# Splitting both end planes of a winograd convolution into rounded parts, with a moved seed and a moved exponential

## The chip, the cores and the metric

One core of one Trainium2 chip runs the whole program. The metric is device time in microseconds, the median of three runs.

## What is computed

A sequence of eight layers over 32 images of 128 channels and 28 x 28 pixels. Cut to what matters:

```python
for idx in range(8):
    x = relu(conv3x3(x, conv_w[idx]) + conv_b[idx])        # 128 -> 128 channels, SAME
    seq = x.mean((-2, -1))
    ht, ct = dsu(seq, ht, ct)                              # small gated cell
    if idx != 0:
        hx, cx = ht[0], ct[0]                              # of image 0 only
        k = k * dsu(k, hx, cx);  v = v * dsu(v.mean((-2, -1)), hx, cx)
        w = softmax(q . k / sqrt(128));  x = x + sum_t w[t] * v[t]
    k, v = append(k, q), append(v, x)                      # q = mean of the relu's output
return x
```

Every later layer of an image thus blends all its earlier layers' outputs, and each layer's factors need the state of image 0 of the same layer.

## The kernel before

**Tasks and slots.** One task is one image in one layer, 256 in all. `plan` (L56) lays them out in slots, mostly one task a slot: 258 slots, of which 36 and 253 hold none. A layer of an image comes at least five slots after its layer before. Image 0 (`leads`) goes first, at slots 0, 5, 10 to 35; its tasks from layer 1 on are `late`: TensorE begins them only after the ends of the task before. `HIST` is the number of rows of 784 pixels that hold the outputs of earlier layers; the last `SCRATCH_ROWS` of them serve as scratch for weight preparation until slot 23. If the plan finds no task whose rows will fit, a slot stays empty.

**The convolution.** A row of 28 pixels is held as its even and its odd pixels, so each plane has 28 x 14 = 392 elements. Output pairs come out of four products (F(2,3) in one direction): two middle ones, of even plus odd and odd minus even, and two end ones, of a plane minus its shifted self. Each product is a sum over three rows of taps, so three matmuls of 392 or 378 columns. For accuracy the middle products are split: terms and weights are rounded to fp32r (`mid_hi`, `w_hi`) and the remainders kept (`mid_lo`, `w_lo`), and three products are made of them, 9 matmuls. The even plane's end is split in the same way (`end_hi`, `end_lo`, blocks 3 to 8 of `end_weight`). The odd plane's end (product 2) is one unsplit fp32 product from `end_terms` itself, three matmuls, which the profile shows as six instructions. The end weights of the layer are streamed from HBM for each task.

**What a slot holds, by engine.** Let the slot's task be `cur`, with `prev`, `near` and `coming` at slots -1, +1, +2, and `behind` at -2.
- TensorE (`step`, L699): first middle product of `cur` (`begin`), the attention scores of `behind` (L640), the rest of that product; `odd_end` and `even_end` of `prev`; the second middle product of `cur` (`middle_sum`). Every fourth slot is a joint slot, in which the small gate products of four tasks are made.
- VectorE (L1092): the seed of `prev` (L1021: the difference bank is set to the first product minus the sum), which `odd_end` waits for; the rest of the attention steps of the task at -3 (L1088, one a layer; `head` of them are done a slot earlier); the maximum of the scores; the end terms of `near` (`form_end`, L1048); the factors and first attention steps of `behind`; the middle terms of `coming` (L1041, L1042).
- ScalarE (L927): end rounding of `cur` (L894, L895), the exponentials of `behind` (L858), the copy of the first product (L853), the middle rounding of `near` (L788), the relu of `prev` (L913), the query, the edges of the end terms of `near` (L886). In a joint slot also the gates' functions.
- GpSimd (L1245): `add_end`, an accumulating DMA that adds `end_terms` to the negated rounding and so leaves the remainder in `end_lo` (L1242); the joint gate arithmetic and state updates (L1193 to L1213); `mid_lo` of `near` in two halves (L1220).
- SyncE streams weights and images and stores results.

Each engine works through its own list in program order; semaphores join them. `end_terms` has `DEPTH` = 3 buffers, which are free again once `conv_done` of the task three before is signalled.

## Time and profile before

| | us |
|---|---|
| median of three runs | 2029.38 (2026.76 to 2032.64) |
| the profiled execution | 2026.66 |
| its span | 2024.9 |
| TensorE busy | 1915.6 (95%) |
| VectorE busy | 1705.5 (84%) |
| ScalarE busy | 1174.3 (58%) |
| GpSimd busy | 974.2 (48%) |
| mean share of the 16 DMA engines: plain queue, GpSimd's queue | 29.1%, 15.2% |

TensorE's busy time is the union of its matmuls; they are pipelined, so a busy TensorE is not one at its peak. A wait is counted on the engine that is idle and put down to what ended it.

### The profile page before, as it was taken

The numbers are of one execution on the slowest core, as the hardware profiler recorded it, in microseconds if no ns is written. First come the engines' busy times: TensorE is split into PE (matmuls) and PEld (weight loads), VectorE is DVE, ScalarE is ACT, GpSimd is POOL, SyncE is SP. The second block draws the span as 40 slices with busy tenths as digits, with TensorE's granted clock in tenths as the row PEclk, the third lists the DMA queues.
The fourth block names the chain that finished last, engine by engine and source line by source line (L and its number), as shares of the span: only waits on it lengthen the run. The fifth ranks groups of instructions, "written<-read, shape, count | busy, mean of one in ns | idle before, by whom it ended". The sixth has DMA issues, their size and how long they took to land.

```text
span 2024.9 us, 33489 instructions
## 1 busy us (share of the span) xinstructions
PE 1915.6 (95%) x9947; PEld 1654.6 (82%) x9947; DVE 1705.5 (84%) x3155; ACT 1174.3 (58%) x3523; POOL 974.2 (48%) x1554
## 2 busy tenths in 40 slices
PE   8998988789999999999999999999999999999985
PEld 7787776778888878888888888888888888888864
DVE  5566678798788898889988888988888887899999
ACT  5565544455656555655666666666666656566553
POOL 3453453435454545544545555455545554555442
PEclk9999999899999999999999999999999999999998
DMA  6553332345454544444444444544445454444432
GB/s 195 153 141 103 95 79 81 81 106 135 115 129 108 132 107 114 128 130 109 126 118 126 127 127 128 135 126 120 117 127 129 127 134 119 110 118 111 102 91 75
DMA packets 86436, 239.81 MB, mean 118 GB/s; under 512 B 10410, under 2 KB 43252, under 8 KB 86260
## 3 DMA queue, kind: packets, MB, share of 16 engines
q1 hardware_dynamic: 49396, 186.28, 29.1%
q0 software_dynamic: 36864, 51.40, 15.2%
q8 instruction: 84, 1.38, 0.3%
q14 instruction: 92, 0.75, 0.1%
HBM read 168.70 MB, written 17.56 MB: 92 GB/s over the span
## 4 chain that ended last, share of the span: by engine, by line
PE 75%; DVE 17%; issue 4%; ACT 2%; POOL 1%; DMA 1%; ACTq 0%; DVEq 0%; SPq 0%; POOLq 0%
PE banks L589 71%; DVE hist_all L1088 7%; DVE banks L1088 3%; PE banks L695 2%; DVE end_terms L1048 1%; PE banks L640 1%; DVE mid_terms L1041 1%; DVE banks L1021 1%; DVE mid_terms L1042 1%; PE banks L683 1%; DVE factors L1071 1%; DMA x_in<-in_x 1%; ACT joint_hidden L823 0%; PE banks L667 0%; POOL mid_lo L1220 0%
## 5 line engine op out<-in xcount | busy, mean ns | idle before, releaser
L1220 POOL TENSOR_TENSOR mid_lo<-mid_terms,mid_hi 128x392 fp32r<-128x392 f32 x512 | 543.3, 1077 | 341.2 <-DVE factors L1071 238.5
L589 PE MATMUL banks<-mid_hi,w_hi 128*128 128x378 f32 (+1 forms) x1536 | 554.0, 361 | 46.1 <-DVE hist_all L1088 34.5
L589 PE MATMUL banks<-end_terms,end_weight 128*128 128x378 f32 (+1 forms) x1536 | 560.2, 502 | 23.1 <-DVE banks L1021 22.7
L1242 POOL DMA_DIRECT2D end_lo<-end_terms x256 | 228.1, 891 | 621.3 <-ACT end_lo L895 613.2
L589 PE MATMUL banks<-mid_lo,w_hi 128*128 128x378 f32 (+1 forms) x1536 | 522.3, 340 | 0.0
L589 PE MATMUL banks<-mid_hi,w_lo 128*128 128x378 f32 (+1 forms) x1536 | 521.9, 340 | 0.0
L589 PEld LDWEIGHTS banks<-end_terms,end_weight 128*128 128x128 f32 x1536 | 289.5, 195 | 170.0 <-issue 38.4
L913 ACT ACTIVATE banks<-banks,conv_bias 128x784 f32<-128x784 f32 x217 | 192.6, 887 | 379.8 <-PE banks L589 379.8
L1088 DVE SCALAR_TENSOR_TENSOR hist_all<-hist_all,factors 128x784 f32<-128x784 f32 x371 | 394.4, 1063 | 3.5
L589 PE MATMUL banks<-end_hi,end_weight 128*128 128x378 f32 (+1 forms) x1536 | 387.6, 387 | 0.0
L589 PEld LDWEIGHTS banks<-mid_hi,w_hi 128*128 128x128 f32 x1536 | 293.4, 191 | 60.8 <-DVE hist_all L1088 44.1
L589 PEld LDWEIGHTS banks<-end_hi,end_weight 128*128 128x128 f32 x1536 | 278.9, 190 | 68.6 <-issue 4.1
L1088 DVE SCALAR_TENSOR_TENSOR banks<-hist_all,factors,banks 128x784 f32<-128x784 f32 x308 | 319.4, 1037 | 5.4
L1021 DVE TENSOR_TENSOR banks<-first_product,banks 128x392 f32<-128x392 f32 x256 | 144.9, 566 | 205.9 <-PE banks L589 205.6
L589 PEld LDWEIGHTS banks<-mid_hi,w_lo 128*128 128x128 f32 x1536 | 293.8, 191 | 0.0
L589 PEld LDWEIGHTS banks<-mid_lo,w_hi 128*128 128x128 f32 x1536 | 293.1, 191 | 0.0
L1088 DVE SCALAR_TENSOR_TENSOR hist_all<-hist_all,factors,banks 128x784 f32<-128x784 f32 x217 | 223.6, 1030 | 6.6
L788 ACT ACTIVATE mid_hi<-mid_terms 128x784 fp32r<-128x784 f32 x256 | 218.1, 854 | 1.2 <-DVE mid_terms L1042 1.2
L1048 DVE TENSOR_TENSOR end_terms<-hist_all 128x728 f32<-128x728 f32 x224 | 208.4, 930 | 0.0
L589 PE MATMUL banks<-end_lo,end_weight 128*128 128x378 f32 (+1 forms) x768 | 175.0, 335 | 0.0
L853 ACT ACTIVATE first_product<-banks 128x392 f32<-128x392 f32 x256 | 125.6, 491 | 61.7 <-PE banks L589 56.0
L894 ACT ACTIVATE end_hi<-end_terms 128x392 fp32r<-128x392 f32 x256 | 135.8, 531 | 27.3 <-DVE end_terms L1048 7.0
(97 smaller groups left out, 2030.1 us busy)
## 6 DMA issues: line engine op xcount, KB each, us to landing
end_weight<-end_weights SPq DMA_DIRECT2D x256, 576.0 KB, 3.7
end_lo<-end_terms POOLq DMA_DIRECT2D x256, 196.0 KB, 3.0
x_in<-in_x SPq DMA_DIRECT2D x32, 392.0 KB, 3.7
out<-hist_all SPq DMA_DIRECT2D x32, 392.0 KB, 5.0
hist_all<-in_L_conv_conv_w SPq DMA_DIRECT2D x8, 576.0 KB, 4.1
end_weights<-hist_all SPq DMA_DIRECT2D x8, 576.0 KB, 3.1
hist_all<-in_L_conv_ih_w SPq DMA_DIRECT2D x1, 48.0 KB
hist_all<-in_L_conv_hh_w SPq DMA_DIRECT2D x1, 48.0 KB
```

Of the source, the lines that this page charges most:

```text
L589: mm = nc.tensor.matmul(bank[:, o0 * HALF:o1 * HALF], w[:, (3 * m if m < 2 else 0) + row, :], (terms if m == 3 else terms[:, m % 2])[:, (o ...
L640: nc.tensor.matmul(score_ps[:, 0:t.layer], query_wide[:, t.attending % 2, :], state[:, t.image, 0, 0:t.layer], start=True, stop=True).then ...
L695: mm = nc.tensor.matmul(joint_ps[:, g, 0:quad.width], w2[:, g * 128:(g + 1) * 128], joint_hidden[:, quad.half, 0:quad.width], start=True, ...
L788: nc.scalar.activation(mid_hi[t.n % 2][:, :, :], mid_terms[t.n % 2][:, :, :], ACT.Copy).then_inc(mid_rounded, 1)
L853: nc.scalar.activation(first_product[:, :], sum_bank(t), ACT.Copy, scale=2.0).then_inc(first_copied, 1)
L894: nc.scalar.activation(end_hi[t.n % 2][:, :], terms, ACT.Copy)
L913: nc.scalar.activation(dst, both_banks(t), ACT.Relu, bias=conv_bias[:, l:l + 1], accum_out=state[:, t.image, 0, l:l + 1]).then_inc(relu_do ...
L1021: nc.vector.tensor_tensor(diff_bank(t), first_product[:, :], sum_bank(t), ALU.subtract).then_inc(seeded, 1)
L1048: nc.vector.tensor_tensor(view(end_terms[t.n % DEPTH][:, :, :], 0, [[PLANE + 1, 2], [HALF, H], [1, HALF - 1]]), view(both, 1, [[PLANE - 1, ...
L1088: ins = nc.vector.scalar_tensor_tensor(dst, planes(layer_of(t, u)), factors[:, b, u:u + 1], acc, ALU.mult, ALU.add)
L1220: nc.gpsimd.tensor_tensor(mid_lo[t.n % 2][:, m, :], mid_terms[t.n % 2][:, m, :], mid_hi[t.n % 2][:, m, :].bitcast(f32), ALU.subtract).then ...
L1242: nc.gpsimd.dma_start(end_lo[t.n % 2][:, :], end_terms[t.n % DEPTH][:, 1, :], accum_op=ALU.add).then_inc(end_rested, 16)
```

## The change

1. The odd plane's end is split like the even one. `end_hi` and `end_lo` hold both planes, rounding covers both, and the adding transfer adds both planes at once. The streamed weights have 12 blocks instead of 9: rounded and remainder for both ends. TensorE's `ends` runs the products with the rounded terms for both planes first (12 matmuls), then waits for the transfer, then runs the 6 with the remainders.
2. `end_terms` has two buffers instead of three. They are free once the adding transfer of the task two before has landed.
3. In the weight preparation, the taps of both sides are copied into `sides` at once, rounded at once and their remainders made at once.
4. `HIST` is 35 and `SCRATCH_ROWS` 10. With these numbers `plan` leaves slots 34, 36 and 254 empty, 259 slots in all; later tasks keep their order for the most part and stand one slot later.
5. Where the coming slot's task is a late one of layer 3 or more and a task stands in this slot, VectorE's seed of this slot's task is done in this slot, behind the end terms of the late task, instead of first thing in the next slot.
6. ScalarE's `exponentials(behind)` stand ahead of the end rounding in slots without an own step of image 0.
7. Code that ran for no task (`negate`, `add_neighbours`, `direct` with `FIRST_ADDED = L`) is removed; the GpSimd sum of the gates is written in place; `copy_first` of a late task no longer depends on a task before it.

The diff, cut to its core:

```diff
-HIST = 36
-SCRATCH_ROWS = 9
+HIST = 35
+SCRATCH_ROWS = 10
-DEPTH = 3
+DEPTH = 2
...
-        end_hi = [sb(f"end_hi{b}", [128, PLANE], f32r) for b in range(2)]
-        end_lo = [sb(f"end_lo{b}", [128, PLANE], f32r) for b in range(2)]
+        end_hi = [sb(f"end_hi{b}", [128, 2, PLANE], f32r) for b in range(2)]
+        end_lo = [sb(f"end_lo{b}", [128, 2, PLANE], f32r) for b in range(2)]
...
-                elif m == 3:
-                    w, hi, lo = end_weight[t.n % W_RING][:, :, :].bitcast(f32r), end_hi[t.n % 2], end_lo[t.n % 2]
-                    pairs = ((w[:, 3:6], hi), (w[:, 6:9], hi), (w[:, 3:6], lo))
                 else:
-                    pairs = ((end_weight[t.n % W_RING], end_terms[t.n % DEPTH]),)
...
+                    w, at = end_weight[t.n % W_RING][:, :, :].bitcast(f32r), 9 - 3 * m
+                    hi, lo = end_hi[t.n % 2][:, m - 2], end_lo[t.n % 2][:, m - 2]
+                    pairs = ((w[:, at:at + 3], hi), (w[:, 6 + at:9 + at], hi), (w[:, at:at + 3], lo))
+                    order = [(row, k) for k in parts for row in rows]
...
-            def odd_end(t):
...
+            def ends(t):
+
+                pe.wait_ge(end_rounded, t.number + 1)
+                pe.wait_ge(w_streamed[t.n % W_RING], 16 * sum(u.n % W_RING == t.n % W_RING for u in TASKS[:t.number + 1]))
                 pe.wait_ge(seeded, t.number + 1)
...
+                product(t, 2, diff_bank(t), parts=(0, 1))
+                product(t, 3, sum_bank(t), parts=(0, 1))
+                pe.wait_ge(end_rested, 16 * (t.number + 1))
+                product(t, 2, diff_bank(t), parts=(2,))
+                product(t, 3, sum_bank(t), parts=(2,)).then_inc(conv_done, 1)
...
             def form_edges(t):
 
-                some(act, conv_done, done_by(t.n - DEPTH))
+                some(act, end_rested, 16 * done_by(t.n - DEPTH))
...
-                terms = end_terms[t.n % DEPTH][:, 1, :]
-                nc.scalar.activation(end_hi[t.n % 2][:, :], terms, ACT.Copy)
-                nc.scalar.activation(end_lo[t.n % 2][:, :], terms, ACT.Copy, scale=-1.0).then_inc(end_rounded, 1)
...
+                terms = end_terms[t.n % DEPTH][:, :, :]
+                nc.scalar.activation(end_hi[t.n % 2][:, :, :], terms, ACT.Copy)
+                nc.scalar.activation(end_lo[t.n % 2][:, :, :], terms, ACT.Copy, scale=-1.0).then_inc(end_rounded, 1)
...
-                if alone:
-                    terms_of_ends(cur, near)
                 if behind and behind.layer and slot > SCRATCH_FREE:
                     exponentials(behind)
+                if alone and cur is not None:
+                    round_end(cur)
...
             def form_end(t):
-                some(dve, conv_done, done_by(t.n - DEPTH))
+                some(dve, end_rested, 16 * done_by(t.n - DEPTH))
...
+            def seeds_before(slot):
+
+                t = AT.get(slot)
+                return t is not None and t.late and t.layer > 2 and AT.get(slot - 1) is not None
...
-                if prev is not None:
+                if prev is not None and not seeds_before(slot):
                     seed(prev)
...
-                if near is not None and near.direct:
+                if near is not None:
                     form_end(near)
+                if seeds_before(slot + 1):
+                    seed(AT[slot])
                 if attends:
                     make_factors(behind)
...
-                nc.gpsimd.dma_start(end_lo[t.n % 2][:, :], end_terms[t.n % DEPTH][:, 1, :],
+                nc.gpsimd.dma_start(end_lo[t.n % 2][:, :, :], end_terms[t.n % DEPTH][:, :, :],
                                     accum_op=ALU.add).then_inc(end_rested, 16)
```

## Rows read from the trace of the kernel before

**Rows 1.** Busy time by stretch: span, then busy us (instructions) by engine, clock, DMA.

```profile
450.00:1000.00 550.00, 536.95 (x2797) 463.70 (x2795) 477.27 (x862) 327.62 (x960) 272.01 (x417) 0.99 0.46 120
1000.00:1650.00 650.00, 649.84 (x3454) 569.41 (x3452) 582.83 (x1074) 403.75 (x1193) 334.86 (x525) 1.00 0.49 126
1650.00:1800.00 150.00, 149.28 (x787) 129.77 (x786) 116.74 (x220) 91.99 (x268) 75.67 (x117) 1.00 0.45 117
1800.00:2025.00 225.00, 191.20 (x965) 160.29 (x963) 212.12 (x352) 114.28 (x346) 96.33 (x149) 0.94 0.37 98
0.00:350.00 350.00, 306.67 (x1548) 261.30 (x1549) 232.50 (x515) 188.03 (x608) 150.66 (x268) 0.94 0.42 120
350.00:450.00 100.00, 81.62 (x409) 70.12 (x408) 84.02 (x138) 48.66 (x149) 44.66 (x79) 0.91 0.38 100
sum 2025.00, PE 1915.56 PEld 1654.59 DVE 1705.47 ACT 1174.33 POOL 974.19; mean PE 319.26 PEld 275.76 DVE 284.24 ACT 195.72 POOL 162.36
```

**Rows 2.** Timeline of VectorE: start us, us, what, in brackets idle before and releaser.

```profile
1043.45 0.57 DVE L1021 TENSOR_TENSOR banks<-first_product,banks 128x392 f32<-128x392 f32 x1 [0.76 <-PE banks L589]
...
1050.31 0.57 DVE L1021 TENSOR_TENSOR banks<-first_product,banks 128x392 f32<-128x392 f32 x1
...
1050.97 0.91 DVE L1048 TENSOR_TENSOR end_terms<-hist_all 128x728 f32<-128x728 f32 x1
...
1057.38 0.56 DVE L1021 TENSOR_TENSOR banks<-first_product,banks 128x392 f32<-128x392 f32 x1
...
1065.29 0.56 DVE L1021 TENSOR_TENSOR banks<-first_product,banks 128x392 f32<-128x392 f32 x1
...
1085.93 0.56 DVE L1021 TENSOR_TENSOR banks<-first_product,banks 128x392 f32<-128x392 f32 x1
...
1093.79 0.57 DVE L1021 TENSOR_TENSOR banks<-first_product,banks 128x392 f32<-128x392 f32 x1 [4.58 <-PE banks L589]
...
1100.65 0.57 DVE L1021 TENSOR_TENSOR banks<-first_product,banks 128x392 f32<-128x392 f32 x1 [0.76 <-PE banks L589]
```

**Rows 3.** Timeline of TensorE in the slots of 1043 and 1050 us.

```profile
1048.47 0.34 PE L589 MATMUL banks<-mid_hi,w_hi 128*128 128x392 f32 x1
...
1050.04 0.34 PE L589 MATMUL banks<-mid_hi,w_hi 128*128 128x392 f32 x1
...
1051.83 2.09 PE L589 MATMUL banks<-end_terms,end_weight 128*128 128x392 f32 x6
...
1055.33 0.34 PE L589 MATMUL banks<-mid_hi,w_hi 128*128 128x392 f32 x1
```

**Rows 4.** Timeline of ScalarE in the slot of 1065 us.

```profile
1065.29 0.53 ACT L894 ACTIVATE end_hi<-end_terms 128x392 fp32r<-128x392 f32 x1
...
1067.20 0.26 ACT L858 ACTIVATE weights<-banks,neg_max 128x1 f32<-128x1 f32 x1 [0.96 <-DVE neg_max L1063]
...
1067.83 0.86 ACT L788 ACTIVATE mid_hi<-mid_terms 128x784 fp32r<-128x784 f32 x1
```

**Rows 5.** Timeline of GpSimd, end of a joint slot and the slot after it.

```profile
1064.44 0.50 POOL L1213 TENSOR_TENSOR state<-state,factor 128x3 f32<-128x3 f32 x1
...
1069.50 2.36 POOL L1220 TENSOR_TENSOR mid_lo<-mid_terms,mid_hi 128x392 fp32r<-128x392 f32 x2 [1.95 <-DVE factors L1071]
```

**Rows 6.** Timeline of TensorE, the score behind that joint slot.

```profile
1065.45 0.28 PE L640 MATMUL banks<-state,query_wide 128*128 128x1 f32 x2
```

**Rows 7.** The tile end_lo: GpSimd's issues (ns min/median/max), and issue to landing.

```profile
L1242 POOL DMA_DIRECT2D end_lo<-end_terms x256: 853/886/1038, 16.7 to 1996.3; - x128
...
DMA to landing us min/median/max: 2.9/3.0/6.4
```

**Rows 8.** Timeline around slot 20, a late one of image 0.

```profile
184.83 0.91 DVE L1048 TENSOR_TENSOR end_terms<-hist_all 128x728 f32<-128x728 f32 x1
...
193.40 4.16 PE L589 MATMUL banks<-end_terms,end_weight 128*128 128x392 f32 x6 [5.64 <-DVE banks L1021]
...
203.31 0.57 DVE L1021 TENSOR_TENSOR banks<-first_product,banks 128x392 f32<-128x392 f32 x1 [4.69 <-PE banks L589]
```

More of the change, by code:

```diff
@@ L25 @@
 QUAD = 4
-FIRST_ADDED = L
 PAIRS = 3
@@ L104, in __init__ @@
         self.late = self.leads and layer > 0
-        self.direct = self.late or layer < FIRST_ADDED
         self.number = self.attending = self.links = self.head = self.row = None
@@ L158, in give_heads @@
         busy[t.n + 1] += 0.57
-        busy[t.n - 1] += 0.91 if t.direct else 0.0
+        busy[t.n - 1] += 0.91
         busy[t.n - (1 if t.late else 2)] += 1.1
@@ L302, in conv_seq_kernel @@
         taken = sb("taken", [128, 2, JOINT])
-        summed = sb("summed", [128, 2, JOINT])
         cell = sb("cell", [128, JOINT])
@@ L430, in x_of @@
             return x_in[t.image % X_RING]
-        def direct_till(t):
-            return sum(u.direct for u in TASKS[:t.number + 1])
-        def added_till(t):
-            return t.number + 1 - direct_till(t)
         def wait_x(eng, t):
@@ L585, in product @@
                     w, terms = pairs[k]
-                    if m == 3 and k == 2 and row == rows[0]:
-                        pe.wait_ge(end_rested, 16 * (t.number + 1))
                     o0, o1 = max(0, 1 - row), H - max(0, row - 1)
                     mm = nc.tensor.matmul(
-                        bank[:, o0 * HALF:o1 * HALF], w[:, (3 * m if m < 2 else 0) + row, :],
-                        (terms if m == 3 else terms[:, m % 2])[:, (o0 + row - 1) * HALF:(o1 + row - 1) * HALF],
-                        start=fresh and row == 1 and k == 0, stop=row == 2 and k == len(pairs) - 1,
+                        bank[:, o0 * HALF:o1 * HALF], w[:, row, :],
@@ L593, in product @@
+                        terms[:, (o0 + row - 1) * HALF:(o1 + row - 1) * HALF],
+                        start=fresh and row == 1 and k == 0, stop=row == 2 and k == 2,
                         skip_group_check=True)
@@ L721, in step @@
                 if prev is not None:
-                    odd_end(prev)
-                    even_end(prev)
+                    ends(prev)
                 if late:
@@ L890, in round_end @@
                 some(act, conv_done, done_by(t.n - 2))
[L891 removed]
+                act.wait_ge(end_formed, t.number + 1)
                 act.wait_ge(edges_formed, t.number + 1)
[L893 to L901 removed]
+                terms = end_terms[t.n % DEPTH][:, :, :]
+                nc.scalar.activation(end_hi[t.n % 2][:, :, :], terms, ACT.Copy)
+                nc.scalar.activation(end_lo[t.n % 2][:, :, :], terms, ACT.Copy, scale=-1.0).then_inc(end_rounded, 1)
             def relu(t):
@@ L944, in step @@
                     own_cells("upd", lead3)
-                if not alone:
-                    terms_of_ends(cur, near)
+                if not alone and cur is not None:
+                    round_end(cur)
                 if late:
@@ L973, in step @@
                     relu(prev)
-                    if late:
-                        copy_first(cur)
+                if late:
+                    copy_first(cur)
+                if prev is not None:
                     make_query(prev)
@@ L1250, in step @@
                     own_end("upd", lead3)
-                if near is not None and not near.direct:
-                    add_neighbours(near)
                 if cur is not None:
```

71 lines of the change are left out of this document (22 added, 49 removed).

## Prediction

> **What bounds the kernel now.** I read the busy time by stretch first [rows 1]. Its last line sums the span: TensorE 1916 us of 2025 (95%), VectorE 1705 (84%), so a gain on TensorE alone meets VectorE soon. From 1000 to 1650 us TensorE has no idle time at all while VectorE is busy 583 of 650 us (90%); before that (450 to 1000) TensorE is idle 13 of 550; after 1800 VectorE is busy 212 of 225 and TensorE 191, so the tail is VectorE's; up to 350 neither is full. Then the timeline of one period of eight slots of the middle stretch. Its seeds (the subtraction at L1021, the first thing VectorE does in a slot) stand at 1043.45 with 0.76 us idle before it, then at 1050.31 and on to 1085.93 with none, and at 1093.79 after 4.58 idle [rows 2]. So six slots of eight, 42.48 us, are VectorE work without a gap, and TensorE is full at the same time: the two are balanced there.
>
> **The odd end's products.** One slot's products for the ends are six instructions for the odd plane (the fp32 product comes as two instructions a row) and nine for the even one, from 1051.83 to 1055.33, 3.50 us. Nine split products take 1048.47 to 1050.04 in the middle sum, start to the start of the next, 1.57 us or 0.174 each [rows 3]. The change makes all 18 split ones: 18 x 0.174 = 3.14. TensorE saves 3.50 - 3.14 = 0.36 us a task. 256 tasks make 92 us, the ceiling of this edit. So the old odd end costs 3.50 - 1.57 = 1.93 us by the rows.
>
> The Trainium skill ("FP8 and Floating Point Precision", TensorE Precision Notes) says that true fp32 makes four passes through the array. By that rule the odd end is 12 passes against 9 products, a saving of 3 x 0.174 = 0.52 us as an estimate, 133 us in all. By the trace it costs 1.93, or 11 such products; the measurement decides, and I use 0.36.
>
> **ScalarE.** Rounding goes from two 128x392 copies (0.53 each) to two of 128x784, which by the middle's rounding take 0.86 each; less the overlap of neighbouring starts that adds about 0.66 us a task [rows 4]. It is busy 404 of 650 us in the full stretch [rows 1], so the total fits; the question is order. Today the rounding starts at 1065.29 while ScalarE still waits for the maximum, the exponential follows at 1067.20, and then the copy of the first product and the middle's rounding, at 1067.83. With the exponentials ahead, the time before them is idle, the rounding fills 1.54 us after them (1067.5 to 1069.1), and the middle's rounding comes 1.54 later, 1069.4, and ends at 1070.2. GpSimd then needs 1.0 to 1.2 for the first half of mid_lo (two take 2.36 [rows 5]): 1071.4. TensorE begins the next task with it at 1071.78 today and wants to at 1071.4 after the change. So this chain, which has over a microsecond to spare now, has none left. It costs nothing while VectorE is on time and as much as VectorE is late otherwise. In slots with no step ahead of the maximum it is 1 us shorter.
>
> **GpSimd behind it.** In a slot with a joint update the whole chain (transfer issue, gate arithmetic, state updates) hangs on the end of rounding. It ends today at 1064.44 + 0.50 = 1064.94, and TensorE's score of the next slot, which waits for it, runs at 1065.45 [rows 5, 6]: 0.5 spare. Rounding ends some 1.2 us later, and TensorE wants the score 0.36 earlier: a stall of about 1.1 us. It falls on one of the two joint slots in eight, since the extra slot (below) shifts the joint updates by one slot against the order, and behind the other no score is due.
>
> **The transfer.** 196 KB become 392. It lands 3.0 us after its issue starts (2.9 to 6.4), 0.89 of which the issue takes [rows 7]. Bounds: nothing more, or double, +3.0; I take +0.9, a little under half of the 2.1 that lie behind the issue, as it is nearer to the rows with the same number of rows to describe. TensorE has most of a slot for it, but with two buffers in place of three VectorE's forming of the next end terms now waits for it too. In the slot of 1065.29 it would be issued at 1069.4, 4.1 after the seed, and land at 8.0; the next seed is 6.9 after this one and the forming can follow by 0.66, as at 1050.97 behind 1050.31 [rows 2]: 7.6. A stall of 0.4, or 0 where VectorE is late, or 2.5 at the upper bound, in two slots of eight; I take 0.7 in all. VectorE's factors, attention steps and next middle terms are queued behind it. The Trainium skill ("DMA: Bandwidth & Descriptors", Anatomy of one DMA) gives 2.0 us plus bytes over 436 per ns; that is an estimate of +0.46 us for the added 200 KB, and by it this stall would be near nothing. The trace's 3.0 for 196 KB is above its 2.5.
>
> **One period after the change.** From the seed at 1043.45 six slots of VectorE work (42.5) and the 0.7: 43.2. The light slot after them is idle on VectorE today, so TensorE sets the rest: 0.6 until the seed is through, 3.14 + 1.57 of products to the next sum, 0.1: 5.4; then one slot at 6.87 - 0.36 = 6.5. That is 55.1. The stalls above overlap with VectorE's lateness mostly; I add 0.6 for them: 55.7 against 57.20 today, from 1043.45 to 1100.65 [rows 2]. 1.5 us of a ceiling of 2.9. Ends: 55.1 to 57.2.
>
> **The long slots.** Before a late task of image 0 the seed stands last in a long row of VectorE work. At slot 20 the end terms are formed at 184.83, the seed comes only at 192.6, and TensorE waited 5.64 for it, until 193.40; then VectorE itself was idle 4.69 until 203.31. This stands three times in all; before the seeds near 250 and 298 VectorE was idle 5.32 and 3.27; the rows are those of the first [rows 8]. With the seed right behind the forming, TensorE works through the ends during that row, and VectorE's later idle time, 4.69 + 5.32 + 3.27 = 13.3 us, is what can go. What is late next is VectorE itself, so no more than that. The moved seed makes VectorE wait about 0.4 for the sum in each. I take 12; ends 6 and 18 (TensorE's own waits, which also bring stretches at 1.2 GHz: the six odd-end instructions take 4.2 there against 2.1).
>
> **The lost row.** 35 rows instead of 36 leave slot 34 empty too, so 259 slots. Its 6.8 us of TensorE work move to slots 40 and on, where TensorE is idle 18 of 100 us [rows 1]. Bounds 0 and 7; I take +3. In the seven late slots the longer rounding stands ahead of the middle's rounding: 0 to 7 x 0.66 = 5, mostly behind TensorE's ends of the task before, +1. Weights: two copies instead of three, wider rounding and subtracting, 24 times about 0.1: +1. Removed negation, neighbour-adding and `direct` code ran never (every task was direct), and `summed` into `taken` changes no cost: 0.
>
> **Sum by stretch** [rows 1]. 1000 to 1650: 650/57.2 = 11.4 periods x 1.5 = 17. 450 to 1000: 73 tasks at the same rate are 14; part of it is VectorE's already, 12. 1650 to 1800: VectorE 78% busy, 20 tasks x 0.36 = 7, I take 6. 1800 on: 1. Up to 350: 36 tasks x 0.36 = 13, I take 9, and the long slots' 12. Against it 3 + 1 + 1. In all 17 + 12 + 6 + 1 + 9 + 12 - 5 = 52. The profiled execution took 2026.66 (span 2024.9); the median of the runs is 2.7 above. 2029.4 - 52 = 1977.
>
> **Rivals.** (a) *VectorE yields.* If its row of work has slack that its busy time hides, or late seeds cost TensorE nothing, the full 92 + 12 - 5 come: 1930. For: VectorE is only 90% busy in the full stretch. Against: six slots in eight without a gap. 0.15. (b) *TensorE's gain is given back in the middle.* The chain rounding, copy, middle rounding, mid_lo becomes the bound of each slot from 450 to 1800, and only start and long slots gain: 9 + 12 - 5 and a little, about 2010. For: it has no slack left by my count. Against: the slots with an early maximum have 1 us more. 0.17. (c) *Slower.* The same chain, from seed to the next but one task's start, closes over two slots. Today's slot averages 57.2/8 = 7.15, and the second slot of the loop is 6.5, so from 2 x 7.15 - 6.5 = 7.8 us on it costs more than it saves. I count 6.1 (1065.29 to 1071.4), and with a joint update 8.2 (from the seed at 1057.38 to the state at 1066.1, less the 0.5 from a task's start to the score). If all were at 8.1, for instance because transfer issue and mid_lo stretch each other (two mid_lo take 2.0 or 2.36), slots would take 7.3: 230 x 0.15 = 35 slower, less 16 at the start: 2048. 0.13. (d) The terms cancel to within 0.3% of the old time, 2029: 0.07. The forecast has 0.48; its own range is 1958 to 1998 (steady period at 55.1 to 56.5, long slots at 6 to 18, the row at 0 to 7).
>
> **Numbers.** Faster by over 0.3% (about what can be told from no change): 0.48 + 0.15 + 0.17 = 0.80; within: 0.07; slower: 0.13. The range takes in (a) and (b), with a few microseconds beyond either, and leaves (c) and (d) out: 1928 to 2014.
>
> **What would show it.** Ends' 18 products in 3.14 us; seeds from gap to gap still 42 to 43 us apart with TensorE now idle in front of its ends, waiting for L1021; idle before the score on the state update of about 1 us once in eight slots; VectorE's forming waiting for the end_lo transfer; the waits of 5.64 and its like gone, and seeds of slots 21, 26 and 31 with no idle time. It is wrong if TensorE waits for mid_lo or the copied first product in most slots, or if the granted clock is at 1.2 GHz in more stretches than now (mean 0.94 of full up to 350 us and after 1800).

## The result, and the profile after

| | before | after |
|---|---|---|
| median of the runs | 2029.08 | 2140.81 (2132.23 to 2158.3) |
| span of the profiled execution | 2024.9 | 2132.5 |
| TensorE busy | 1915.6 | 1888.9 |
| VectorE busy | 1705.5 | 1792.2 |
| adding transfer, issue to landing (median) | 3.0 | 4.3 |

The changed kernel takes 1.0563 times the time of before, 95% interval 1.0533 to 1.0593: 112 us slower, where 52 us faster were forecast. 2140.8 is far outside the range, on the other side.

Two of the pieces came out as worked out. The timeline of TensorE, changed kernel, from the first of the 18 end products to the next sum:

```profile
1201.78 2.26 PE L577 MATMUL banks<-end_hi,end_weight 128*128 128x392 f32 x12
1203.87 1.22 PE L577 MATMUL banks<-end_lo,end_weight 128*128 128x392 f32 x6
1204.93 0.34 PE L577 MATMUL banks<-mid_hi,w_hi 128*128 128x392 f32 x1
```

1204.93 - 1201.78 = 3.15 us against 3.50 in [rows 3]. And the seed of the first long slot stands right behind the end terms, where it came 7.8 us behind those of 184.83 us before [rows 8]. VectorE's timeline, first the seed of before, then the changed kernel:

```profile
192.59 0.56 DVE L1021 TENSOR_TENSOR banks<-first_product,banks 128x392 f32<-128x392 f32 x1
```

```profile
183.07 0.91 DVE L1021 TENSOR_TENSOR end_terms<-hist_all 128x728 f32<-128x728 f32 x1
184.11 0.57 DVE L994 TENSOR_TENSOR banks<-first_product,banks 128x392 f32<-128x392 f32 x1
```

So TensorE has less to do, and is idle. The stretches that answer to [rows 1] (busy us and instructions of TensorE, its weight loads, VectorE, ScalarE, GpSimd, then clock, DMA share and GB/s):

```profile
450.00:1000.00 550.00, 505.05 (x2898) 480.52 (x2897) 479.94 (x825) 352.86 (x929) 269.81 (x407) 0.98 0.64 168
1000.00:1650.00 650.00, 595.33 (x3397) 569.52 (x3395) 572.05 (x970) 411.88 (x1087) 304.94 (x471) 0.97 0.63 164
```

In 1000 to 1650 us VectorE is busy about as long as before (572 us against 583, of 650) with a tenth fewer instructions (970 against 1074), and TensorE has 55 us of gaps where it had none. Its granted clock, which was 1.00 there, is 0.97, so part of the stretch runs at the lower of its two levels, 1.2 GHz. Which waits are new, in the table of waits of the changed kernel (engine, what waits, for what: us, times, longest):

```profile
ACT weights L845 <- DVE neg_max L1036: 440.9, 197, 7.9
DVE banks L994 <- PE banks L577: 119.1, 56, 8.3
PE banks L577 <- DVE hist_all L1061: 100.9, 76, 5.5
DVE end_terms L1021 <- DMA end_lo<-end_terms: 73.9, 50, 3.6
PE banks L628 <- POOL state L1193: 29.8, 26, 2.3
PE banks L577 <- POOL mid_lo L1200: 22.3, 19, 11.2
DVE end_terms L1029 <- DMA end_lo<-end_terms: 19.5, 11, 2.9
```

The table of before has these for the first and the third line, and none of VectorE for the transfer:

```profile
ACT weights L858 <- DVE neg_max L1063: 149.5, 116, 4.3
PE banks L589 <- DVE hist_all L1088: 34.5, 36, 5.2
```

The third is TensorE's first matmul of a task: its pair of banks holds an older task's blend until VectorE's last attention step. TensorE hardly waits for `mid_lo`, the chain that my rival (c) priced.

The chain of waits says how they hang together. Its sum by line, 1000 to 1600 us, first of before, then of the changed kernel:

```profile
by line: PE banks L589 93.6%; PE banks L695 2.2%; PE banks L640 1.5%; PE banks L683 1.0%; issue 0.4%; POOL taken L1193 0.2%; POOL mid_lo L1220 0.2%; POOL state L1211 0.1%; POOL state L1213 0.1%; ACT joint_hidden L823 0.1%; ACT end_hi L894 0
```

```profile
by line: PE banks L577 31.8%; DMA end_lo<-end_terms 24.0%; DVE banks L1061 9.3%; issue 6.5%; DVE hist_all L1061 6.2%; DVE end_terms L1021 3.3%; ACT end_lo L873 2.8%; DVE mid_terms L1014 2.7%; ACT end_hi L872 2.1%; DVE banks L994 2.0%; DVE m
```

Before, this stretch is TensorE alone. Now a quarter of it is the adding transfer. One pass of the chain, in order of time (start us, us, what):

```profile
1225.66 0.08 DVE neg_max L1036
1225.77 0.04 ACT weights L845
...
1226.02 0.85 ACT end_hi L872
1226.87 0.76 ACT end_lo L873
1227.62 0.29 issue
1227.91 5.95 DMA end_lo<-end_terms
1233.89 0.92 DVE end_terms L1021
...
1235.29 0.96 DVE banks L1061
1236.27 1.05 DVE banks L1061
1237.35 1.05 DVE banks L1061
1238.42 1.04 DVE hist_all L1061
...
1239.51 1.15 PE banks L577 x3
```

Maximum, exponential, two roundings, transfer, the end terms of two tasks on (its buffer is free once the transfer has landed), attention steps, the banks, TensorE's next task: 13.9 us from the maximum to that matmul. The loop runs through the maximum because the exponential now stands ahead of the roundings in ScalarE's list.

In the first of these two slots VectorE itself gets slower. The timeline of GpSimd and VectorE, changed kernel:

```profile
1228.90 2.34 POOL L1200 TENSOR_TENSOR mid_lo<-mid_terms,mid_hi 128x392 fp32r<-128x392 f32 x2
...
1229.20 1.15 DVE L1014 TENSOR_TENSOR mid_terms<-hist_all 128x392 f32<-128x392 f32 x1
...
1230.27 1.38 DVE L1015 TENSOR_TENSOR mid_terms<-hist_all 128x392 f32<-128x392 f32 x1
```

These take 0.56 us each when no `mid_lo` runs beside them. By groups (busy us, mean ns), first before, then after:

```profile
L1042 DVE TENSOR_TENSOR mid_terms<-hist_all 128x392 f32<-128x392 f32 x224 | 147.4, 658 | 0.0
L1041 DVE TENSOR_TENSOR mid_terms<-hist_all 128x392 f32<-128x392 f32 x224 | 137.3, 613 | 0.6
```

```profile
L1014 DVE TENSOR_TENSOR mid_terms<-hist_all 128x392 f32<-128x392 f32 x224 | 197.0, 880 | 11.5 <-POOL mid_lo L1200 10.8
L1015 DVE TENSOR_TENSOR mid_terms<-hist_all 128x392 f32<-128x392 f32 x224 | 167.8, 749 | 0.0
```

284.7 us became 364.8: 80 of the 87 us by which VectorE's busy time grew.

### The profile page after: what moved, and what is told of

Read it like the earlier page. It is cut to its first block, busy times and chain, and to the rows that moved or that the text cites. A ratio compares the mean times of both kernels' runs of the same rounds, so it can differ in the third digit from the quotient of the medians.

```text
span 2132.5 us, 34727 instructions
## 1 busy us (share of the span) xinstructions
PE 1888.9 (89%) x10709; PEld 1799.1 (84%) x10709; DVE 1792.2 (84%) x3155; ACT 1312.0 (62%) x3496; POOL 977.3 (46%) x1550
## 4 chain that ended last, share of the span: by engine, by line
PE 34%; DVE 28%; DMA 15%; issue 9%; ACT 7%; POOL 7%; ACTq 0%; DVEq 0%; POOLq 0%; SPq 0%
PE banks L577 32%; DMA end_lo<-end_terms 14%; DVE hist_all L1061 9%; DVE banks L1061 7%; DVE end_terms L1021 2%; ACT end_lo L873 2%; DVE banks L994 2%; DVE mid_terms L1014 2%; DVE mid_terms L1015 2%; POOL mid_lo L1200 2%; ACT end_hi L872 2%; POOL state L1191 1%; DVE factors L1044 1%; POOL taken L1173 1%; POOL state L1193 1%
## 5 line engine op out<-in xcount | busy, mean ns | idle before, releaser
L577 PE MATMUL banks<-mid_hi,w_hi 128*128 128x378 f32 (+1 forms) x1536 | 569.3, 371 | 145.7 <-DVE hist_all L1061 100.9
L577 PE MATMUL banks<-end_hi,end_weight 128*128 128x378 f32 (+1 forms) x3072 | 614.7, 351 | 16.5 <-DVE banks L994 15.5
L577 PEld LDWEIGHTS banks<-end_hi,end_weight 128*128 128x128 f32 x3072 | 561.9, 198 | 27.5 <-issue 24.9
L1200 POOL TENSOR_TENSOR mid_lo<-mid_terms,mid_hi 128x392 fp32r<-128x392 f32 x512 | 550.4, 1107 | 64.2 <-DVE factors L1044 39.7
L1061 DVE SCALAR_TENSOR_TENSOR hist_all<-hist_all,factors 128x784 f32<-128x784 f32 x360 | 383.2, 1064 | 3.6
L1061 DVE SCALAR_TENSOR_TENSOR banks<-hist_all,factors,banks 128x784 f32<-128x784 f32 x319 | 330.9, 1037 | 5.8
L845 ACT ACTIVATE weights<-banks,neg_max 128x2 f32<-128x2 f32 (+6 forms) x224 | 58.9, 263 | 441.2 <-DVE neg_max L1036 440.9
L577 PE MATMUL banks<-end_lo,end_weight 128*128 128x378 f32 (+1 forms) x1536 | 314.1, 340 | 11.4 <-DMA end_lo<-end_terms 11.3
L577 PEld LDWEIGHTS banks<-end_lo,end_weight 128*128 128x128 f32 x1536 | 274.2, 190 | 16.1 <-DMA end_lo<-end_terms 15.7
L1021 DVE TENSOR_TENSOR end_terms<-hist_all 128x728 f32<-128x728 f32 x224 | 207.8, 928 | 74.1 <-DMA end_lo<-end_terms 73.9
L872 ACT ACTIVATE end_hi<-end_terms 128x784 fp32r<-128x784 f32 x256 | 217.4, 849 | 5.1 <-DVE end_terms L1031 1.7
L873 ACT ACTIVATE end_lo<-end_terms 128x784 fp32r<-128x784 f32 x256 | 216.7, 846 | 0.0
```

The source lines that it names most:

```text
L577: mm = nc.tensor.matmul(bank[:, o0 * HALF:o1 * HALF], w[:, row, :], terms[:, (o0 + row - 1) * HALF:(o1 + row - 1) * HALF], start=fresh and ...
L845: nc.scalar.activation(weights[:, b, 0:l], score_ps[:, 0:l], ACT.Exp, bias=neg_max[:, b, :], accum_out=weights[:, b, l:l + 1]).then_inc(ex ...
L872: nc.scalar.activation(end_hi[t.n % 2][:, :, :], terms, ACT.Copy)
L873: nc.scalar.activation(end_lo[t.n % 2][:, :, :], terms, ACT.Copy, scale=-1.0).then_inc(end_rounded, 1)
L1021: nc.vector.tensor_tensor(view(end_terms[t.n % DEPTH][:, :, :], 0, [[PLANE + 1, 2], [HALF, H], [1, HALF - 1]]), view(both, 1, [[PLANE - 1, ...
L1061: ins = nc.vector.scalar_tensor_tensor(dst, planes(layer_of(t, u)), factors[:, b, u:u + 1], acc, ALU.mult, ALU.add)
```

## The experiments

Ratios are to the kernel before on the same chip, with 95% intervals; the runs are from several chips, on which the kernel before takes 2027.7 to 2029.6 us, so a difference of two medians is good to a few us. A period is the time from the first matmul of task 120 to that of task 208 in the trace, divided by 11, so of eight tasks: 57.25 us before, 63.04 after.

**Which edit costs it.** In the changed kernel, the rounding ahead of the exponentials again:

```diff
-                if behind and behind.layer and slot > SCRATCH_FREE:
-                    exponentials(behind)
                 if alone and cur is not None:
                     round_end(cur)
+                if behind and behind.layer and slot > SCRATCH_FREE:
+                    exponentials(behind)
```

> The changed kernel with one edit undone: in slots without an own step of image 0, ScalarE rounds the end terms ahead of the exponentials again. Theory 1 (collision): the exponentials ahead make end rounding and with it middle rounding and mid_lo later, so that GpSimd's mid_lo runs beside VectorE's middle terms and stretches them; VectorE's middle terms fall from 197 + 168 us of busy time towards the 147 + 137 of before, ScalarE's 441 us of waiting for the maximum falls below 200, the time falls by 60 us or more, to 2040 to 2080. Theory 2 (landing): the wait of VectorE for the adding transfer with two buffers is the cause; the transfer is issued some 1.5 us earlier in half the slots, so its 93 us of waiting fall to below 40, but the collision stays and the time falls by 30 to 50, to 2090 to 2110. Rival 3 (size): the transfer's and the products' size decide and not the order: the factors wait for late exponentials, 2120 to 2160.

2023.56 us, 0.9980 (0.9967 to 0.9994), period 57.81: below all three ranges. Its table of waits has this:

```profile
DVE inv_sum L1042 <- ACT weights L845: 54.5, 54, 2.6
...
PE banks L628 <- POOL state L1193: 18.0, 17, 2.0
...
DVE end_terms L1029 <- DMA end_lo<-end_terms: 1.9, 2, 1.0
```

The price of the old order is in the first line: VectorE waits 54.5 us for the exponentials. But VectorE's waits for the transfer are gone but for 2.8 us (1.9 here, 0.9 at L1021). The one moved call costs 117 us. TensorE's instructions are the same in both kernels, and yet their busy time is not; first the changed kernel, then this one:

```profile
PE 1888.9 (89%) x10709; PEld 1799.1 (84%) x10709; DVE 1792.2 (84%) x3155; ACT 1312.0 (62%) x3496; POOL 977.3 (46%) x1550
PE 1847.0 (91%) x10709; PEld 1776.5 (88%) x10709; DVE 1754.6 (87%) x3155; ACT 1332.5 (66%) x3496; POOL 969.6 (48%) x1550
```

So 42 of the 108 us between the two spans (2132.5 and 2024.3) are TensorE at work for longer, and 66 are TensorE idle. The mean granted clock is 0.957 in the first and 0.971 in the second, and from 1000 to 1650 us 0.97 and 1.00. The lower clock is thus a part of the price and no separate cause, as the one moved call brings it and takes it away. The same call moved in the kernel before, nothing else:

> The kernel before with one edit of the change alone: in slots without an own step of image 0 the exponentials stand ahead of the end rounding. Theory 1 (collision through the order): ScalarE waits for the maximum 300 us or more instead of 149.5, rounding and mid_lo come later, VectorE's two middle-terms lines grow from 285 us to over 310, and the time grows by 15 to 60 us. Rival (the order hurts only with the doubled rounding): within 6 us of before.

2037.51 us, 1.0041 (1.0026 to 1.0056). So it costs 8 us there. The order needs a partner.

**The partner.** The transfer moves one plane (the remainder of the other is left out), both are still rounded, exponentials ahead:

```diff
-                nc.gpsimd.dma_start(end_lo[t.n % 2][:, :, :], end_terms[t.n % DEPTH][:, :, :],
+                nc.gpsimd.dma_start(end_lo[t.n % 2][:, 0, :], end_terms[t.n % DEPTH][:, 0, :],
```

> The changed kernel, but the adding transfer moves the even-column-difference plane 0 alone (196 KB; the remainder of the other plane is left out, so its end_lo holds the negated rounding). Landing falls from 4.3 to about 3.0 us. Theory 2 (landing) expects the waits of 93 us to fall to under 30 and the time to fall by 40 to 70, to 2070 to 2100. Theory 1 (collision) expects a smaller part, as mid_lo is no earlier: 2110 to 2130.

2105.72 us, 1.0385 (1.0368 to 1.0403); it lands after 3.1 us instead of 4.3, and VectorE's end terms still wait 39.8 us for it at L1021. The time lies between the ranges of the two theories. The length of the transfer is worth 35 us. Then the rounding of the second plane is left out as well, and the first plane's parts serve both ends:

```diff
-                    hi, lo = end_hi[t.n % 2][:, m - 2], end_lo[t.n % 2][:, m - 2]
+                    hi, lo = end_hi[t.n % 2][:, 0], end_lo[t.n % 2][:, 0]
...
-                terms = end_terms[t.n % DEPTH][:, :, :]
-                nc.scalar.activation(end_hi[t.n % 2][:, :, :], terms, ACT.Copy)
-                nc.scalar.activation(end_lo[t.n % 2][:, :, :], terms, ACT.Copy, scale=-1.0).then_inc(end_rounded, 1)
+                terms = end_terms[t.n % DEPTH][:, 0, :]
+                nc.scalar.activation(end_hi[t.n % 2][:, 0, :], terms, ACT.Copy)
+                nc.scalar.activation(end_lo[t.n % 2][:, 0, :], terms, ACT.Copy, scale=-1.0).then_inc(end_rounded, 1)
```

> The changed kernel, exponentials ahead, but only the first of the two end planes is rounded and moved by the adding transfer, and its pair of parts is used for both ends; the other plane's rounding and remainder are left out of the computation. Theory (the exponentials ahead cost 8 us with one rounding of some 0.67 us behind them and 117 us with two planes because the doubled rounding sends the transfer and the middle rounding late): with one plane the roundings are as short as before, the time falls to 2030 to 2060 us, and ScalarE's waits for the maxima to below 370 us. Rival (the loss lies with TensorE's shorter tasks and the new joint places, not with the length of the rounding): it stays at 2090 us or more, near the 2106 us of the kernel whose transfer alone was halved.

1994.38 us, 0.9828 (0.9812 to 0.9844): another 111 us, lower than either theory had it. And with the rounding first:

> As the kernel with one plane rounded and moved (1994 us; the other plane's rounding and remainder are left out), but with the rounding ahead of the exponentials again. Theory (the loss is a product of the order and of the length of the rounding): with the short rounding the order is worth little, as in the kernel before, so the time is within 12 us of 1994. Rival (the order costs by itself, and the second plane's rounding costs by itself, in either order): it falls far below 1994, towards 1994 - 117 = 1877 us.

1988.41 us, 0.9808 (0.9788 to 0.9828). The four times side by side, in us:

| | one plane rounded and moved | both |
|---|---|---|
| rounding first | 1988.4 | 2023.6 |
| exponentials ahead | 1994.4 | 2140.8 |

The order alone costs 6, the longer rounding and transfer alone 35, both together 152. The rest, 111 us, comes only where both meet, and it is the loss. All four kernels stream the larger end weights (768 KB a task instead of 576) and run the same number of matmuls, so neither of these is the cause by itself.

**By which way.** A third buffer for the end terms, for which another history row goes, in the changed kernel and in the one with the rounding first:

```diff
-HIST = 35
+HIST = 34
-DEPTH = 2
+DEPTH = 3
```

> The changed kernel with three buffers of end terms again, for which a row of history goes (34 rows, 260 slots, one empty slot more). Theory 1 (collision): VectorE's waits for the transfer (93 us) are gone, but the middle terms keep their 365 us of busy time, and the time falls by no more than 30, to 2110 to 2130. Theory 2 (landing): the waits were the cause; the time falls by 60 to 90, to 2050 to 2080. Rival 3: no change but the empty slot, 2140 to 2150.

> Both edits at once: rounding ahead of the exponentials and three buffers with 34 rows. If theories 1 and 2 hold each for a part, the time comes near the blind forecast's working, 1990 to 2030; if the cause is neither, it stays above 2080.

2098.09 us, 1.0346 (1.0319 to 1.0373), and 2036.34 us, 1.0042 (1.0027 to 1.0057); the first lies between the ranges of its theories, the second above the one expected. With three buffers the end terms wait for no transfer; the order still costs 2098.1 - 2036.3 = 62 us of 117. So 55 go by way of the buffer. (The row that it takes costs the other kernel 13.)

The other way is `mid_lo` beside VectorE's middle terms. In the kernel before I held `mid_lo` back until VectorE had done its first attention steps:

```diff
-                    pool.wait_ge(link, behind.links + 2)
+                    if behind.leads or behind.head < behind.layer:
+                        pool.wait_ge(link, behind.links + 2 + (0 if behind.leads else behind.head))
+                    else:
+                        pool.wait_ge(attended, behind.attending + 1)
```

> The kernel before with one wait changed: GpSimd's mid_lo waits until VectorE's head steps of the slot are done and not only until the factors are made, so that it starts when VectorE turns to the middle terms. Nothing else moves, ScalarE's order is the old one. Theory 1 (collision): VectorE's middle-terms lines grow from 285 us to 380 or more, and since six slots in eight are VectorE work without a gap the time grows by 50 to 120 us. Rival (stretching is a by-product that costs nothing, the loss is in waits): lines grow but the time stays within 15 us.

2261.87 us, 1.1149 (1.1132 to 1.1165): 233 us, far more than the 50 to 120 expected. Its groups and waits:

```profile
L1042 DVE TENSOR_TENSOR mid_terms<-hist_all 128x392 f32<-128x392 f32 x224 | 273.9, 1223 | 0.0
```

```profile
PE banks L589 <- POOL mid_lo L1220: 136.7, 127, 6.7
```

The stretch is there without any other part of the change, but TensorE waited for `mid_lo` too, so its price can't be read off. For that I took one operand away in the changed kernel (the true remainder is left out):

```diff
-                nc.gpsimd.tensor_tensor(mid_lo[t.n % 2][:, m, :], mid_terms[t.n % 2][:, m, :], mid_hi[t.n % 2][:, m, :].bitcast(f32),
-                                        ALU.subtract).then_inc(ready, 1)
+                nc.gpsimd.tensor_scalar(mid_lo[t.n % 2][:, m, :], mid_terms[t.n % 2][:, m, :], 0.5, 0.0,
+                                        ALU.mult, ALU.add).then_inc(ready, 1)
```

> The changed kernel, but GpSimd's remainders of the middle are half of the middle terms, by an operation that reads one operand, in place of the middle terms less their rounded part; the true remainder is left out. Theory (VectorE's middle terms, which read two operands, are held up by a GpSimd instruction that reads two): the middle terms on VectorE fall from 880 and 749 ns to some 600 ns each, VectorE's busy time by 40 us or more, and the whole to under 2110 us; if GpSimd's own instruction stays at 1.1 us, nothing but its operands has changed. Rival (any GpSimd instruction of that size beside them holds them up, or another cause): the middle terms stay at 700 ns or more and the whole within 10 us of 2141.

2078.93 us, 1.0246 (1.0220 to 1.0273), and the groups:

```profile
L1200 POOL TENSOR_SCALAR mid_lo<-mid_terms 128x392 fp32r<-128x392 f32 x512 | 288.8, 593 | 62.6 <-DVE factors L1044 37.6 <-ACT mid_hi L775 17.5
L1014 DVE TENSOR_TENSOR mid_terms<-hist_all 128x392 f32<-128x392 f32 x224 | 139.3, 622 | 3.5 <-POOL mid_lo L1200 2.9
L1015 DVE TENSOR_TENSOR mid_terms<-hist_all 128x392 f32<-128x392 f32 x224 | 138.4, 618 | 0.0
```

VectorE's busy time falls by 110 us (to 1682.7), the kernel's by 62: the stretch is real, but its period is still 62.12, and the transfer has 13.7% of the chain from 1000 to 1600 us. GpSimd's instruction itself went from 1107 to 593 ns, so this run does not tell the second operand from the shorter time, nor the end of the stretch from what GpSimd's shorter list gives by itself. How much of the 62 belongs to the order:

> The changed kernel with the rounding ahead of the exponentials (2024 us) and the middle remainders that read one operand (the true remainder is left out). Theory (the stretch belongs to the late remainders): with the rounding first little is to be gained, since the middle terms are stretched by 0.15 us only: 2000 to 2015 us, and the order of the exponentials is still worth 65 us or more with these remainders. Rival (GpSimd's shorter remainders are worth 60 us in any order): under 1975 us.

1985.00 us, 0.9781 (0.9765 to 0.9797). With the rounding first, too, 39 us go, more than I expected: this kernel pays for `mid_lo` too. The order is worth 94 us with these remainders and 117 without, so 23 go by way of `mid_lo`, in the stretch or in its own length. Last, both ways shut, exponentials ahead:

> The changed kernel with the middle remainders that read one operand (2079 us, the true remainder is left out) and besides a third buffer for the end terms (one more history row goes for it: 34). Theory (stall and stretch are the two ways in which the late rounding costs, and they are separate): the third buffer gives the 43 us that it gave the changed kernel, to 2030 to 2045 us, and no wait of the end terms for the transfer is left. Rival (a third way is behind both, the late rounding holds the middle rounding and TensorE itself): it stays above 2060 us.

2023.22 us, 0.9974 (0.9961 to 0.9988). The third buffer gives 56 us here, more than in the changed kernel (43). The partner of this kernel with the rounding first was not run; if its third buffer costs the 13 us that it costs above, it stands at 1998, and 25 of the 117 us are left without a name. So both ways together hold some 92 of the order's 117 us: the buffer 55 to 69 and `mid_lo` 23 to 37, by which of them is shut first. For the rest the waits of the two kernels with a third buffer have a place, first exponentials ahead, then rounding first:

```profile
PE banks L628 <- POOL state L1193: 63.4, 51, 2.3
```

```profile
PE banks L628 <- POOL state L1193: 27.6, 29, 2.0
```

This is TensorE's score, which waits for GpSimd's state update, and that stands behind the transfer's issue and so behind the late rounding. It is 36 us longer with the exponentials ahead, and 43.3 us in the last kernel. What this wait costs by itself was not tested. ScalarE's wait for the maxima is no measure of the loss: it is 368.0 us in the kernel with one plane, in which the order costs 6.

**The lost row.** The kernel before with the row numbers of the change, where a late task's copy of the first product no longer hangs on a task before it:

```diff
-HIST = 36
-SCRATCH_ROWS = 9
+HIST = 35
+SCRATCH_ROWS = 10
```

> The kernel before with 35 rows of history and 10 scratch rows alone, slots 34, 36 and 254 empty. My sum took +3 us, bounds 0 and 7. Rival: the joint slots, which this shifts by one slot against the order of the layers from slot 100 on, cost or gain more than 10 us.

2044.05 us, 1.0070 (1.0053 to 1.0087), period 59.09. So the row costs 15 us. Its plan puts most tasks one slot later against the slots in which GpSimd does the joint sums. I moved those sums, in the kernel before one slot later, and in kernels with 35 rows back to their old place, with the same edit:

```diff
-for _n in range(0, SLOTS, QUAD):
-    _members = [AT[k] for k in range(_n, _n + QUAD) if k in AT and AT[k].layer and not AT[k].leads]
+STARTS = [*range(0, 48, QUAD), 48, 51, 54, *range(57, SLOTS + QUAD, QUAD)]
+for _n, _end in zip(STARTS, STARTS[1:]):
+    _members = [AT[k] for k in range(_n, _end) if k in AT and AT[k].layer and not AT[k].leads]
```

> The kernel before, with the groups of four tasks that GpSimd adds up jointly moved by one task against the order of the layers (groups of three at tasks 48, 51 and 54, then groups of four from 57, 61 and so on); nothing is added or taken away in any task. Theory (the lost row cost 15 us, not 3, because the plan with 35 rows shifts the joint sums by one against the layers): a period of eight tasks between tasks 120 and 208 goes from 57.25 us to 58.5 to 59.1, as in the kernel with 35 rows alone, and the whole to 2044 to 2052 us. Rival (the lost row costs by its rows, and the joint sums may stand anywhere): the period stays within 0.3 us of 57.25 and the whole within 4 us of 2029.

2035.94 us, 1.0032 (1.0016 to 1.0048), period 57.73: 7 us, between the two expectations.

> The kernel before with 35 history rows and ten scratch rows, as in the changed kernel (2044 us), and the joint sums moved back to where they stood against the layers with 36 rows. Theory (the joint sums' place is the larger part of the loss in the stretch of tasks 120 to 208): its period falls from 59.1 us to 57.6 or less and the whole to 2025 to 2034 us. Rival (the place matters little, as moving it alone cost 7 us): 2037 to 2044 us.

2026.35 us, 0.9993 (0.9982 to 1.0004), period 57.34. With the sums in their old place the lost row costs nothing that can be measured. That they gave 18 us back here and cost 7 alone is not explained by these runs. In the changed kernel with the rounding first:

> The changed kernel with the rounding of the end terms ahead of the exponentials again (2024 us), and besides the groups of four for GpSimd's joint sums moved back to where they stood against the layers before. Theory of the shifted joint sums: the period between tasks 120 and 208 falls from 57.8 us to 56.0 to 56.6, the stretch of tasks 120 to 208 by 13 to 20 us, and the whole to 2000 to 2010 us, below both kernels. Rival: 2024 us within 4, the period at 57.8.

2014.26 us, 0.9925 (0.9903 to 0.9948), period 56.75: 9 us less than without the edit, where 14 to 24 were expected, and below both kernels. In the changed kernel as it is:

> The changed kernel with the exponentials ahead of the rounding as it has them (2141 us), and the joint sums moved back to where they stood against the layers before. If the lateness that the exponentials cause and the place of the joint sums are separate losses, the gain is that of the kernel with the rounding first, 13 to 20 us, to 2121 to 2128 us. If the loss of 117 us is mostly the late rounding meeting late joint sums, it falls by 50 us or more, to under 2090 us.

2122.15 us, 1.0439 (1.0409 to 1.0469): 19 us of gain. With the sums in their old place the order still costs 2122 - 2014 = 108 us, so nearly all of its price is there without the moved sums.

**The moved seed.** Alone in the kernel before:

> The kernel before with the moved seed alone (slots 14, 19, 24, 29 and 34 do the seed behind the end terms of the late task). My sum took 12 us for it with slot 34 empty, 6 to 18; with slot 34 held there is one more such slot. Expected 2010 to 2020. Rival: VectorE's wait for the sum and later idle time take it back, within 4 us of before.

2020.28 us, 0.9957 (0.9942 to 0.9972): 9 us. And taken out of the changed kernel with the rounding first, by `seeds_before` never being true:

> The changed kernel with the rounding ahead of the exponentials (2024 us), and the sum of the two products in its old place in the long slots too. If the moved sum is worth here what it is worth in the kernel before, 8.8 us, this kernel takes 2030 to 2036 us, and most of the difference stands in the tasks from 208 on and in the first hundred. Rival (with the shorter TensorE work it gives more, as VectorE bounds these slots): over 2036 us.

2024.30 us, 0.9984 (0.9968 to 1.0001), against 2023.56 with it; 2030 to 2036 were expected. Its first 35 tasks take 340.6 us in the trace against 334.4, 6 us more, but the medians don't differ; what becomes of those 6 us is open.

## Why the prediction was wrong

**ScalarE's order: the step that failed.** I wrote of the chain behind the roundings that it "costs nothing while VectorE is on time and as much as VectorE is late otherwise", and gave edit 6 no term of its own: 0.6 us a period stood for all stalls together. It cost 117 us. I had all of its pieces: the roundings 1.54 us behind the exponential, the transfer behind them, two buffers in place of three, the end terms in VectorE's list ahead of factors and attention steps. I closed no loop over them. With the exponentials ahead, VectorE's lateness delays ScalarE's roundings, these the transfer, and the transfer VectorE: lateness comes back to where it began. With the rounding first, a slot's rounding does not wait for that slot's maximum, and VectorE's waits for the transfer are 2.8 us. The third buffer shuts this way and gives back 55 of the 117; the rest goes by `mid_lo` and, in part, by ways that no run isolates. That I called VectorE full in six slots of eight should have told me that "on time" was the exception.

**The transfer.** Forecast +0.9 us within bounds of 0 and 3.0; the median went from 3.0 to 4.3, +1.3 (4.0 with the rounding first). A stall of 0.7 us in eight slots, 0.7 x 32 = 22 us in all, became 73.9 + 19.5 = 93.4. The size of the median transfer was nearly right; the time of its issue was not, nor its tail: by the traces 80 of the 256 transfers of the changed kernel take over 5 us, against 2 before and 25 with the rounding first, and the mean goes from 3.25 to 4.93. The Trainium skill ("DMA: Bandwidth & Descriptors", Anatomy of one DMA) gives 2.0 us plus bytes over 436 per ns, an estimate of 2.9 us for 392 KB; the trace has 4.0 to 4.3, and the measurement decides.

**Rounding under a free engine.** I let the added 0.66 us pass because "the total fits", and followed the order along `mid_lo` and the score, each for one slot. With the rounding first, where nothing else goes wrong, the second plane's rounding and transfer cost 35 us. Without them the kernel takes 1988, near the forecast of 1977: the forecast fits a kernel whose second rounding is free. That it comes so near is luck in part, as its terms for the row and for the split are both off.

**What was not in the sum.** VectorE's middle terms beside `mid_lo`: +80 us of VectorE's busy time, an engine that I had as one of the two bounds. Their groups of before held it: 658 and 613 ns against 560 alone. With the rounding first the two lines are 318.9 us (161.9 and 157.0), so 46 of the 80 belong to the order. And TensorE's first matmul of a task, which waits for VectorE to clear the bank pair: 34.5 to 100.9 us.

**The lost row.** Forecast +3 with bounds of 0 and 7; measured +15. I counted the empty slot, and not that the joint sums stay on multiples of four while the tasks move by one. I had seen the shift, and used it only for the score behind a joint slot.

**The split.** Forecast 0.36 us a task on TensorE: right (3.15 measured for 3.14). Its worth in the full stretch was forecast at 1.5 us a period. With the rounding first it is 59.09 - 57.81 = 1.28 against the kernel that has only the lost row (the moved seed changes nothing there: 57.24 against 57.25). In all 2044 - 2024 = 20 us of the 45 - 2 that I had for it, seed apart, and with the joint sums in their old place 2026 - 2014 = 12: stretches outside the full one gave less. TensorE's busy time fell by 27 us in the changed kernel and by 69 with the rounding first, not by 92; the mean granted clock was 0.957 and 0.971 against 0.975 before. A lower clock was one of my two signs of being wrong; the other, waits for `mid_lo` or the copied first product in most slots, did not come (22.3 and 12.6 us).

**The long slots.** Forecast 12 us (6 to 18): 9 in the kernel before, within the bounds; in the changed kernel with the rounding first nothing measurable is left. **The score behind a joint slot.** Forecast 1.1 us once in eight slots, 35 us in all: 29.8 in 26 cases, so the size is right. The number of cases is not fixed by the plan: with the third buffer they are 51.

**The rivals.** (c) had the side and the first links, rounding ahead of the copy and the middle's rounding, and a loop over two slots, with a chance of 0.13 and 2048 us. Its last links were others: it ends in `mid_lo` and TensorE, which waited for it 22 us only. The loop that the chain of waits shows goes by the transfer and the buffer. The forecast, (a) and (b) all took VectorE's lateness as given from outside.

**The sum as measured:** 2029 + 15 for the row, - 20 for split and seed, + 117 for the order is 2141. Each term is the step from one measured kernel to the next, so the sum has to close and proves nothing by itself.

## What to carry over

Before one engine's instructions are moved behind a wait, follow what is issued behind them until it comes back to the engine waited for; a transfer and a buffer count is enough to close the loop, and in a closed loop a delay is not hidden by idle time but handed on. A change that moves all tasks by one slot must be read against everything that stands on fixed slots. And an order that costs 8 us in one kernel may cost 117 in the next, so the edits of a bundle are to be measured one by one and in pairs.

## What the runs showed of the hardware

A subtraction or sum on VectorE that reads two fp32 operands of 392 elements from SBUF takes 0.56 us alone. Of the 512 middle terms in the changed kernel's trace, the 298 with no `mid_lo` beside them take 0.56 on average, and the 55 that lie to more than 80% beside one take 1.32; single ones reach 3.29. With the shorter `mid_lo` that reads one operand, 37 such take 0.78. The Trainium skill ("SBUF — State Buffer", SBUF: two separate sides) has the pair of ports that VectorE and GpSimd share as a lock held for a whole instruction by whichever starts first, between a VectorE instruction with two SBUF inputs and a GpSimd one that reads SBUF. The trace agrees: 1.32 - 0.56 = 0.76 us lies within the 1.1 us of one `mid_lo` instruction, and 3.29 - 0.56 = 2.73 asks for more than one in a row.

An adding transfer from SBUF to SBUF took 3.0 us at 196 KB and 4.0 to 4.3 at 392 KB, in the median, and one of 392 KB in the chain above 5.95. And an fp32 matmul triple that was replaced by nine fp32r ones freed 0.35 us, though its own instructions were six.
